# Ten small tiles allocated behind the large ones in a gated attention kernel

### Which function is being tuned?

```python
xn = _layernorm(x)                               # over the last axis
scores = (xn @ QK) @ xn.T / sqrt(128)            # 512 x 512 for each sequence
s = softmax(scores) @ xn @ VO
h = silu(xn @ w_gate.T) * (xn @ w_up.T)          # 384 hidden units
g = silu(h @ w_down.T)
return x + s * g
```

### Which lines change?

The allocations of eps, minus_half and ones (which stood behind ident and warm), of stats, mean_var, var_eps and rstd (behind x_all) and of neg_max, row_sum and recip (behind xv_lo) move behind the last large tile, scaled. Each of these tiles has at most 192 bytes in a partition; the first three take 96 bytes together, as every tile begins at a multiple of 32 bytes. No instruction, wait or transfer is changed.

```diff
         ident = sb("ident", [P, P])
         warm = sb("warm", [P, T], F32R)
-        eps = sb("eps", [P, TILES])
-        minus_half = sb("minus_half", [P, TILES])
-        ones = sb("ones", [P, 1])
         qk_f = sb("qk_f", [P, D])
...
         x_all = sb("x_all", [P, BATCHES, TILES * D])
-        stats = sb("stats", [P, 2, TILES, 6])
-        mean_var = sb("mean_var", [P, 2, TILES, 2])
-        var_eps = sb("var_eps", [P, TILES])
-        rstd = sb("rstd", [P, TILES])
         xc = sb("xc", [P, TILES, D])
...
         xv_lo = [sb(f"xv_lo{p}", [P, TILES, D], F32R) for p in range(2)]
-        neg_max = [sb(f"neg_max{p}", [P, TILES]) for p in range(2)]
-        row_sum = [sb(f"row_sum{p}", [P, TILES]) for p in range(2)]
-        recip = [sb(f"recip{p}", [P, TILES]) for p in range(2)]
         probs = [sb(f"probs{i}", [P, T]) for i in range(TILES)]
...
         scaled = sb("scaled", [P, TILES * D])
+        eps = sb("eps", [P, TILES])
+        minus_half = sb("minus_half", [P, TILES])
+        ones = sb("ones", [P, 1])
+        stats = sb("stats", [P, 2, TILES, 6])
+        mean_var = sb("mean_var", [P, 2, TILES, 2])
+        var_eps = sb("var_eps", [P, TILES])
+        rstd = sb("rstd", [P, TILES])
+        neg_max = [sb(f"neg_max{p}", [P, TILES]) for p in range(2)]
+        row_sum = [sb(f"row_sum{p}", [P, TILES]) for p in range(2)]
+        recip = [sb(f"recip{p}", [P, TILES]) for p in range(2)]
```

### What does the profiler show before the change?

One profiled execution on the slowest core, in us unless ns is written; L12 is line 12 of the kernel. 1 busy time (PEld: TensorE's weight loads), 2 busy tenths in 40 slices (PEclk: granted clock), 3 DMA queues, 4 the chain that ended last, 5 costly groups with the idle time before them and its releaser, 6 DMA issues.

```text
span 234.3 us, 4572 instructions
## 1 busy us (share of the span) xinstructions
PE 228.4 (97%) x1369; PEld 197.8 (84%) x1369; DVE 211.6 (90%) x467; ACT 183.8 (78%) x422; POOL 166.4 (71%) x166
## 2 busy tenths in 40 slices
PE   7999999999999999999999999999999999999994
PEld 4877889898898989888898888889888888988893
DVE  4799799998989899898989989898998989899775
ACT  2587897869699796969979696997969689787961
POOL 3667358859685886958688596858959588844751
PEclk9999999999999999999999999999999999999998
DMA  6500000101301030100301012010401001001002
GB/s 203 156 33 3 1 1 3 45 1 45 92 0 45 0 134 0 45 0 0 134 0 45 0 45 90 0 45 0 133 1 45 0 0 45 0 1 48 30 14 90
DMA packets 5880, 9.21 MB, mean 39 GB/s; under 512 B 624, under 2 KB 2032, under 8 KB 5872
## 3 DMA queue, kind: packets, MB, share of 16 engines
q1 hardware_dynamic: 5440, 8.59, 10.6%
q10 hardware_dynamic: 432, 0.52, 0.7%
HBM read 4.92 MB, written 4.19 MB: 39 GB/s over the span
## 4 chain that ended last, share of the span: by engine, by line
PE 94%; DMA 2%; ACT 1%; DVE 1%; ACTq 0%; issue 0%; DVEq 0%
PE front_ps L346 23%; PE score_ps L346 19%; PE ffn_ps L346 14%; PE probsT_ps L425 12%; PE gate_ps L346 10%; PE up_ps L346 9%; PE front_ps L356 3%; PE ffn_ps L481 3%; DMA wu_i<-in_w_up_t 2%; PE probsT_ps L346 1%; DVE sgT L1030 0%; ACT probs L733 0%; ACT q_hi L710 0%; ACT wu L794 0%; ACTq L701 0%
## 5 line engine op out<-in xcount | busy, mean ns | idle before, releaser
L272 POOL TENSOR_TENSOR h_lo<-h,h_hi 128x512 fp32r<-128x512 f32 x47 | 60.2, 1292 | 41.2 <-ACT h_hi L718 41.2
L965 DVE TENSOR_REDUCE neg_max<-score_ps 128x1 f32<-128x512 f32 x64 | 43.3, 679 | 3.3 <-PE score_ps L346 3.3
L733 ACT ACTIVATE probs<-score_ps,neg_max 128x512 f32<-128x512 f32 x64 | 44.4, 704 | 2.3 <-DVE neg_max L965 2.3
L960 DVE TENSOR_TENSOR probsT_lo<-probsT_ps,probsT_hi 128x512 fp32r<-128x512 f32 x64 | 43.2, 680 | 0.4 <-ACT probsT_hi L738 0.4
L738 ACT ACTIVATE probsT_hi<-probsT_ps 128x512 fp32r<-128x512 f32 x64 | 38.3, 603 | 1.3 <-PE probsT_ps L425 1.3
L425 PE MATMUL probsT_ps<-ident,probs 128*128 128x128 f32 x256 | 37.6, 273 | 0.4 <-ACT probs L733 0.4
L744 ACT ACTIVATE tanh_g<-gate_ps 128x512 f32<-128x512 f32 x48 | 29.0, 604 | 10.6 <-PE up_ps L346 10.5
L971 DVE SCALAR_TENSOR_TENSOR act_g<-tanh_g,gate_ps 128x512 f32<-128x512 f32 x48 | 32.8, 683 | 2.9 <-ACT tanh_g L744 2.1
L425 PEld LDWEIGHTS probsT_ps<-ident,probs 128*128 128x128 f32 x256 | 30.5, 140 | 5.2 <-ACT probs L733 0.9
L346 PE MATMUL front_ps<-probsT_hi,xv_hi 128*128 128x256 f32 x124 | 34.7, 280 | 0.0
L346 PE MATMUL front_ps<-probsT_hi,xv_lo 128*128 128x256 f32 x124 | 34.6, 279 | 0.0
(11 more groups left out here) (125 smaller groups left out, 550.0 us busy)
## 6 DMA issues: line engine op xcount, KB each, us to landing
x_all<-in_x SPq DMA_DIRECT2D x15, 256.0 KB, 2.6
out_dram<-x_all SPq DMA_DIRECT2D x15, 256.0 KB, 2.0
out_dram<-x_all SPq DMA_DIRECT2D x2, 128.0 KB, 1.7
wg_i<-in_w_gate_t ACTq DMA_DIRECT2D x1, 192.0 KB, 3.1
wu_i<-in_w_up_t ACTq DMA_DIRECT2D x1, 192.0 KB, 5.0
wd_i<-in_w_down_t SPq DMA_DIRECT2D x1, 192.0 KB, 4.6
x_all<-in_x ACTq DMA_DIRECT2D x1, 128.0 KB, 3.0
x_all<-in_x SPq DMA_DIRECT2D x1, 128.0 KB, 2.8
```

The lines of the kernel that those rows point to most:

```text
L272: nc.gpsimd.tensor_tensor(h_lo[p][j][:, :], h[j][:, :], h_hi[p][j][:, :].bitcast(F32), ALU.subtract).then_inc(h_lo_ready[j], 1)
L733: nc.scalar.activation(probs[i][:, :], score_ps[i % 2][:, :], ACT.Exp, bias=neg_max[p][:, i:i + 1], accum_out=row_sum[p][:, i:i + 1]).then ...
L960: nc.vector.tensor_tensor(probsT_lo[p][:, :, s], probsT_ps[i % 2][:, :].rearrange("p (k t) -> p k t", k=TILES), probsT_hi[p][:, :, s].bitc ...
L965: nc.vector.tensor_reduce(neg_max[p][:, i:i + 1], score_ps[i % 2][:, :], AX.X, ALU.max, negate=True).then_inc(max_done[i], 1)
```

### What were the times without the change?

| | before |
|---|---|
| median of 3 runs | 235.1 us (234.95 to 236.04) |
| profiled execution, its own time | 236.37 us |
| its span in the profile | 234.3 us |
| TensorE matmuls busy | 228.4 us (97%) |
| TensorE weight loads busy | 197.8 us (84%) |
| VectorE busy | 211.6 us (90%) |
| ScalarE busy | 183.8 us (78%) |
| GpSimd busy | 166.4 us (71%) |
| granted TensorE clock, mean | 0.997 |

### What was predicted before the run?

The prediction took TensorE to bound the kernel, with 94% of the span given to it by the chain of waits. Its terms summed to 0 us on the path, and it forecast 234.6 us, range 229.0 to 236.2.

### Did it help?

Run time stayed within half a per cent, up by 0.32%.

| | before | after |
|---|---|---|
| median of 20 runs each | 235.54 us (234.86 to 236.71) | 236.6 us (235.75 to 237.33) |
| ratio to before, 95% interval | | 1.0032 (1.0017 to 1.0048) |
| profiled execution, its own time | 236.37 us | 236.36 us |
| its span | 234.3 us | 234.3 us |
| TensorE matmuls busy | 228.4 us | 227.6 us |

The changed kernel is slower by 0.3%, which is small and yet clear of the scatter. (The ratio on record is not the quotient of the two medians, which is 1.0045.) The two profiled executions have the same span all the same, because the one of before is among that kernel's longer ones: its first products, up to the first score product, run at a slower pace (256-column products begin 0.21 us apart there, against 0.12 after), and that score product begins at 10.68 us, against 10.19 us after. So spans can't be compared here.

What follows compares the result with a forecast made beforehand.

Steps and rivals of the forecast that it cites:

- the same: Whole kernel: the case of no difference in time that matters, with 0 us on the path; chance 0.54.
- That TensorE bounds the kernel and that only its own pace can count: Whole kernel: TensorE holds 94% of the span, so shorter operations on other engines buy nothing in a middle step.
- the start at 32 bytes off 64 costs nothing: TensorE's products: 512 columns cost twice 256, so no fixed cost per product from a cut first line; 0 us.
- The strongest way to the faster side: All engines' accesses touch two lines, slowing TensorE; without that, 16 steps give back 3.5 us, for 231.5 us; faster 0.36.
- the two paces of the attention products: 256-column products: 0.116 us beside GpSimd's h_lo, 0.114 without, laid to other engines' work; both expected to stay, 0 us.
- The way to the slower side: Whole kernel: tiles that now collide more after the move, costing under 1%; chance 0.10 for slower.

### Why was the prediction right or wrong?

The forecast was no difference that matters, 234.6 us with a range of 229.0 to 236.2. The kernel came out at 236.6 us beside 235.54 before, slower by 0.32% (0.17 to 0.48%). So the likeliest of its three cases, the same, held if 0.3% is called the same; the range and the direction did not, as it had been laid far to the faster side. That the time lies 0.4 us above the range is in part chance: the forecast started from 235.1 us, the median of three runs, and the same kernel came out at 235.54 in twenty.

**The main cause.** A step is the work on one sequence. The change altered how far the large tiles begin from each other, modulo 256 bytes, and with it the pace of TensorE's attention products. These load weights from xv while they stream probsT. Before, probsT began 192 bytes further than xv within 256 bytes; with the 192 bytes of small tiles between them taken out, both begin at the same place. In each step they run in two stretches, six and eighteen in a row. From the sixth of the eighteen on, the pace went from 113.3 to 119.6 ns a product, and the 24 of a step went from 2,778 to 2,854 ns. The other products gave 25 ns back, so that a step takes 13,775 ns in place of 13,724: 51 ns on some 15 steps are 0.8 us. That it is the distances and not the alignment is shown by two kernels that separate them. With all large tiles 32 bytes off a multiple of 64 again, but the small tiles still at the end, the step took 13,783 ns and the kernel 1.0040 times the time of before (1.0016 to 1.0065). With the small tiles left in place and all large tiles pushed to multiples of 64, the step took 13,739 ns and the ratio was 1.000 (0.9977 to 1.0024). And gaps of 320 and 192 bytes in two places, which put back all distances between the large tiles behind ident and warm while the small tiles stay at the end, gave 13,733 ns and the pace of 113.3 ns in every step; its timed ratio, 1.0022 (1.0002 to 1.0042), does not tell it from the changed kernel. The distance from xv to probsT alone explains a part: with probsT alone moved by 192 bytes, 24 products fell from 2,861 to 2,828 ns, 33 of the 76 ns. The rest came back in every step only with the other distances put back too.

**That TensorE bounds the kernel and that only its own pace can count: right.** It holds 93% of the chain after as 94% before, and the whole difference is found in the starts of its products.

**That the start at 32 bytes off 64 costs nothing: right.** The argument was that 512 columns take twice the time of 256, so there is no fixed cost per product. With the kernel before aligned to 64 bytes the step moved by 15 ns (13,739 against 13,724), and with the changed kernel put 32 bytes off it moved by 8 (13,783 against 13,775). That memory has lines of 64 bytes, which the argument took for granted, no run shows. The strongest way to the faster side, accesses that touch two lines, fell with the same two kernels; by its own terms, 3.5 us off 235.1, it would have given 231.6 us and not 231.5.

**That the two paces of the attention products come from the neighbours, and that both would stay: wrong, and this step failed.** The prediction read 0.116 us beside GpSimd's h_lo and 0.114 without it as the work of the other engines. The trace of before speaks against that already: h_lo ends at 103.21 + 2.55 = 105.76 us, the eighteen begin after it, and yet the first five go at (106.55 - 105.96) / 5 = 0.118 us. The 0.114 was read from the sixth on. The first of the eighteen:

```profile
105.96 0.28 PE L346 MATMUL front_ps<-probsT_hi,xv_hi 128*128 128x256 f32 x1
```

After the change the eighteen go at 0.120 us from the sixth on, while the other engines do the same work at the same length (h_lo's mean is 1,293 ns, against 1,292). The pace goes with the distance between the two tiles that TensorE itself reads: 119.6 to 119.9 ns at 0 or 256 bytes, 117.8 at 64, 113.3 or 117.8 at 192. The prediction said that the change moves addresses by 32 bytes, which is so within a block of 64 alone: the large tiles move by 96, 416 or 608 bytes according to where they stand, and so their distances change. It looked at each tile's own address and never asked what the change did to the distance of two tiles, and so it put the change on the path at nothing; 51 ns a step were measured.

**The way to the slower side, tiles that now collide more, by under 1%: the nearest to what came, with a chance that was too small.** It had 0.10, and no tiles were named and no size was worked out. Measured in a step, it is 76 ns more in the 24 attention products, less 25 ns elsewhere.

The Trainium skill, in "SBUF — State Buffer", section "Who interferes with whom", gives TensorE two read ports, one for the streamed operand and one for the weights, and calls them independent. The measurement differs: with probsT alone moved by 192 bytes against the weights, the same product went from 119.7 to 117.8 ns, in one step of twelve to 113.3. That the two reads meet inside the memory is the natural reading, and only argued; the runs show the dependence on the distance, not its place in the chip. The tiles from xc to xv moved as one block in all kernels, so that xv is the partner rests on what is in use: during the eighteen products of the trace after, TensorE reads xv throughout, and of the others only xc is touched, by GpSimd from 106.20 to 107.24 us, while the pace is the same 0.12 us before that ends and after.

**What stays open.** With 192 bytes between xv and probsT the pace is 113.3 ns in all steps of three kernels (that of before, that of before aligned, and that with both gaps), but where the weights lay 0 bytes from xT and 192 from h it was 117.8 ns in eleven of twelve steps of one kernel and in six of twelve of another. At one set of addresses both paces occur, so something other than the addresses chooses between them; what it is was not found. The 25 ns that the other products gave back aren't explained by each product's own distance: from start to start, the scores took 15 ns less a step and the products of h with wd 15 less, though their distances stayed at 0, while gate and up, whose distance went from 64 to 0, took 17 more. One reason may be that the weights of the next product are loaded while one streams, as this line of before shows, which begins together with the product ahead of its own at 103.89 us; it was not tested.

```profile
103.89 0.19 PEld L346 LDWEIGHTS front_ps<-probsT_lo,xv_hi 128*128 128x128 f32 x1
```

### What carries over to other kernels?

Where TensorE has no gaps, a move of tiles can change its pace: look at how far the tiles of each streamed and loaded pair begin from each other, here modulo 256 bytes, before looking at their alignment. An allocation that seems to waste a few bytes can be the one that keeps two streams apart, and one distance can't be tuned by itself: 192 bytes ahead of probsT quickened the attention products by 26 ns a step and, as the tiles behind moved along, cost the others 48. An effect of 0.3% is read from the step between two marks of the loop, not from the span, which differs from run to run by more than that.

### What did the runs show of the hardware?

- For this pair the place counts modulo 256 bytes or a part of it: 256 bytes more between xv and probsT changed the step by 6 ns (13,781 against 13,775), while 192 bytes in the same place took the attention products from 2,854 to 2,828 ns a step.
- The same 256-column product, with the clock granted in full, begins 113.3, 117.8 or 119.6 to 119.9 ns after the one before it, as the mean of each step's long run (eighteen in a row, from the sixth start to the last) in every kernel here, with no value between: in the kernel with 192 bytes between xv and probs the long run took one or the other of the first two for a whole stretch, at the same addresses.
- The best distance isn't the same for all products. The products that stream h against wd take 1,549 to 1,564 ns a step in the six kernels where the two begin at the same place modulo 256 bytes, and 1,569 to 1,578 in the five where they are 64 or 192 bytes apart, the opposite of what the attention products want.
- A start at a multiple of 64 bytes or 32 off it made no difference that could be seen to TensorE, VectorE, ScalarE or GpSimd: where the start alone changed, TensorE's step moved by 15 and by 8 ns, and VectorE's probsT_lo took 682 ns after and 680 before, ScalarE's h_hi 627 in both, GpSimd's h_lo 1,293 and 1,292.
